# The output of a graph and LSTM block is turned by products with the identity that add up in PSUM, in place of an addition on GpSimd and a transpose

## Chip, cores and metric

One core of one Trainium2 chip. The metric is the device time of the whole kernel in microseconds, the median over several runs; lower is better. Five engines work beside one another, each with its own queue, and wait for each other on semaphores: PE (TensorE), DVE (VectorE), ACT (ScalarE), POOL (GpSimd) and SP (SyncE, which here only starts transfers).

## The reference, cut to what matters

The input x has 64 batches of 128 rows (times) by 128 features, in float32. Two blocks follow one another. The first runs two graph convolutions and then, for p = 1 to 4, an LSTM over windows of p rows; the last hidden state of each window replaces the last row of that window in h. Its result h is added to x. The second block normalises x, multiplies by the normalised graph and by two linear layers with batch norm.

```python
h = jnp.maximum(_layernorm(x, axis=-1), 0.0)
x = x + _L0_gnn_ref(h, adj, ...)     # two convolutions, then for p in 1..4:
    ...
        wins = h[:, :nw * p, :].reshape(Bv * nw, p, Hd)
        last = _lstm_last(Wih[p - 1], Whh[p - 1], bih[p - 1], bhh[p - 1], wins)
        h = h.at[:, idx, :].set(last.reshape(Bv, nw, Hd))
h = jnp.maximum(_layernorm(x, axis=-1), 0.0)
x = x + _L1_gnn_ref(h, adj, ...)     # A_hat @ h, linear, batch norm, relu, linear, batch norm
```

## The kernel before

**Tiles.** A tile is 4 batches; there are 16, numbered 0 to 15. `X` holds x with time on the partitions, 512 columns a tile. The hidden state is kept the other way round, features on the partitions, and in two parts that add up to it: `h_hi`, of a type that PE multiplies in one pass (float32r), and the remainder `h_lo`. Both are laid out as tile, time, batch, so the values of one batch of a tile lie at every fourth element. A product with weights is three products (L895 to L897): high by high, low by high, high by low.

**LSTM jobs.** The batches are cut into 8 groups of two tiles. A job is one step of the LSTM of one p for one group. PE makes four gates by 24 products, ACT applies sigmoid or tanh (L493), POOL multiplies input and candidate gate (L443), DVE multiplies the forget gate with the cell (L773) and adds (L777), ACT takes the tanh of the cell (L508), DVE multiplies by the output gate (L752) and writes the high part (L759), and POOL subtracts to get the low part (L436). Jobs alternate between two sets of PSUM banks and of gate buffers.

**The closing loop.** The last step of p = 4 is done for groups 0 and 1 in the ordinary way. The other six jobs, groups 2 to 7, are interleaved with the start of the second block. `closing_loop` is run by PE, ACT, DVE and POOL alike. Iteration i (2 to 7) starts job i and then handles tiles n = 2i-4 and 2i-3; after the last job, a tail handles what is left. The work on tile n is skewed over several slots. In slot n:

- POOL adds the high and low part of tile n+1 into one of two buffers, `pre1` and `u2` (L455; the profile calls them pre and u). This is the gather. It is also the step that brings times of one batch together.
- PE turns tile n with four transposes, one a batch, into PSUM bank 4 (L970).
- DVE adds that bank to X (L817) and computes statistics: for tile n-1 the small operations on four columns (L622 to L635), for tile n `bn_stats` (L616).
- POOL computes the reciprocal root for tile n-1 (L386, L388), ACT normalises tile n-2 (L488), PE multiplies tile n-3 by the graph (L889), ACT copies it (L578), PE multiplies tile n-4 by the first linear layer in two halves (L960), ACT copies these to y (L569), and DVE takes the statistics of y for tile n-5 (L836).

PE's order in one iteration is: the 24 products of the job; then for each of the two tiles first linear (half 0), turn, graph, first linear (half 1). DVE's is: cell of job i (L773, L777); tile n: L817, small statistics, bn_stats, then the hidden state of job i (L752, L759), then y statistics; the second tile the same without the hidden state. Bank 4 is single: PE may turn tile n+1 only when L817 has read tile n (`x_added`).

The first iterations of `closing_loop` are written out for each engine, up to i = 4, and i = 5 to 7 are a hardware loop. A second stage of the kernel follows the closing loop: batch norm, the second linear layer, the turn back and the output. It has no part in the change.

Of the kernel before, what the change touches and what calls it, by code (L numbers as in the profile page):

```python
# [22 lines left out]
P = 128  # L23
NB = 64
TB = 4
NT = NB // TB
TC = TB * P
GB = 8
NG = NB // GB
# [39 lines left out]
def job_at(body, start, i, q):  # L69

    def counts(k):
        return (1, n_gates(k), n_gates(k) - 1, n_gates(k) - 3)
    each = [counts(k) for k, _, _ in body]
    at = [a + sum(e) * i + (e[0] if q else 0) for a, e in zip(start, zip(*each))]
    k, g0, dg = body[q]
    return Job(k, g0 + dg * i if dg else g0, q, *at)


def run_starts():

    at, out = [NT, 3 * NT, 2 * NT, 0], []
    for body, n in stage_runs():
        out.append((body, n, at))
        end = job_at(body, at, n, 0)
        at = [end.number, end.gates, end.ifg, end.full]
    return out, at


RUNS, LAST_START = run_starts()
# [9 lines left out]
def last_job(g):  # L99

    return Job(LAST, g, 0, *(a + e * (g - 2) for a, e in zip(LAST_START, (1, 4, 3, 1))))
# [14 lines left out]
def at_least(engine, sem, value):  # L116

    if isinstance(value, int) and value < 1:
        return
    engine.wait_ge(sem, value)  # L120


def gnn_kernel(nc, x, graph, gcn_b, lstm_w, lstm_b, lin1_w, lin2_w, vec1, vec2, out):
    f32, f32r = mybir.dt.float32, mybir.dt.float32r
    ACT, ALU, AX = mybir.ActivationFunctionType, mybir.AluOpType, mybir.AxisListType.X
    ds = bass.ds

    with ExitStack() as ctx:
        def sb(name, shape, dt=f32):
            return ctx.enter_context(nc.sbuf_tensor(name, shape, dt))  # L130

        def sem(name):
            return ctx.enter_context(nc.semaphore(name))
# [6 lines left out]
        h_hi = nc.alloc_sbuf_tensor_at("h_hi", [P, NT, P, TB], f32r, offset=base)  # L140
        h_lo = nc.alloc_sbuf_tensor_at("h_lo", [P, NT, P, TB], f32r, offset=base + HB)
# [3 lines left out]
        rec_hi = sb("rec_hi", [P, NG, GB * 64], f32r)  # L145
# [9 lines left out]
        pre1 = sb("pre1", [P, TB, P])  # L155
        h1 = sb("h1", [P, TB, P])
        u2 = sb("u2", [P, TB, P])
        h0_hi = rec_hi[:, NG - 1, :]
        h0_lo = rec_lo[:, NG - 1, :]
        hsum = (pre1, u2)  # L160
        agg2 = (agg[:], h1[:, :, :].rearrange("p b t -> p (b t)"))
        xn = c[:, NG - 1:NG, :]
        zt = gates[:, 0]
# [4 lines left out]
        ident = sb("ident", [P, P])  # L168
# [24 lines left out]
        ps = ctx.enter_context(nc.psum_tensor("ps", [P, 8, TC], f32))  # L193
# [7 lines left out]
        ident_ready = sem("ident_ready")  # L201
# [35 lines left out]
        hid_ready = sem("hid_ready")  # L237
        hid_hi_ready = sem("hid_hi_ready")
        hid_lo_ready = sem("hid_lo_ready")
        hsum_ready = sem("hsum_ready")  # L240
        back_done = sem("back_done")
        x_added = sem("x_added")
        lin1_done = sem("lin1_done")
# [17 lines left out]
        def windows(p):  # L261
            return P // p
# [13 lines left out]
        def tile_of(h, t):  # L276
            return h[:, ds(t, 1), :, :]
# [6 lines left out]

            return columns.rearrange("p (o t b) -> p o t b", o=1, b=TB)

        def by_batch(tile):

            return tile.rearrange("p o t b -> p o b t")

        def skewed_loop(engine, body, n_stages, lead=0):

            for i in range(n_stages):
                body(i, 0, i)
            with engine.Fori(n_stages, NT) as i:
                body(i, 0, n_stages - 1)
            for i in range(NT, NT + n_stages - 1):
                body(i, i - NT + 1, n_stages - 1)  # L300

        def lstm_slots(engine, slot):

            prev = None
            for body, n, start in RUNS:
                def pair(i, prev):
                    for q in range(2):
                        job = job_at(body, start, i, q)  # L310
                        slot(job, prev, (body, n))
                        prev = job
                pair(0, prev)
                if n > 1:
                    with engine.Fori(1, n) as i:
                        pair(i, job_at(body, start, i - 1, 1))
                prev = job_at(body, start, n - 1, 1)
            return prev
# [3 lines left out]

            return job.number - 1 if isinstance(job.g, int) and job.g == 2 else job.number

        def closing_loop(early, tile, engine, n_stages):

            def iteration(i):  # L330
                early(last_job(i))
                for u in range(2):
                    n = 2 * i - 4 + u
                    tile(n, u, 0, min(n, n_stages - 1) if isinstance(n, int) else n_stages - 1, last_job(i))
            peeled = 2 + (n_stages + 1) // 2
            for i in range(2, peeled):
                iteration(i)
            with engine.Fori(peeled, NG) as i:
                iteration(i)
            for n in range(2 * NG - 4, NT + n_stages - 1):  # L340
                tile(n, n % 2, max(0, n - NT + 1), n_stages - 1, None)

# [31 lines left out]
        def _(pool):  # L374
# [51 lines left out]
            def low_part(job):  # L426
                (p, s), g, q = STAGES[job.k], job.g, job.q
                n = GB * windows(p)
                pool.wait_ge(hid_hi_ready, job.number + 1)
                if s < p - 1:  # L430
                    lo_at, hi_at = rec_lo[:, ds(g, 1), 0:n], rec_hi[:, ds(g, 1), 0:n]
                    hid = gates[:, q, O_:O_ + 1, 0:n]
                else:
                    lo_at, hi_at = positions(h_lo, g, p, s), positions(h_hi, g, p, s)
                    hid = as_positions(gates[:, q, O_, 0:n], p)
                nc.gpsimd.tensor_tensor(lo_at, hid, hi_at.bitcast(f32), ALU.subtract).then_inc(hid_lo_ready, 1)  # L436
                if job.k == LAST:
                    pool.wait_ge(hid_lo_ready, job.number + 1)
# [12 lines left out]
            prev = lstm_slots(pool, slot)  # L451


            def gather(t, u):
                nc.gpsimd.tensor_tensor(hsum[u][:, None, :, :], by_batch(tile_of(h_hi, t).bitcast(f32)),  # L455
                                        by_batch(tile_of(h_lo, t).bitcast(f32)), ALU.add).then_inc(hsum_ready, 1)

            def rstd_and_gather(n, u, first, last, job):
                if first == 0 and not (isinstance(n, int) and n + 1 >= NT):
                    at_least(pool, back_done, n)  # L460
                    gather(n + 1, 1 - u)
                if isinstance(n, int) and n == 0:
                    low_part(prev)
                if job and u == 1:
                    low_part(job)
                if first <= 1 <= last:
                    layernorm_rstd(NT + n - 1, f_ready)
            gather(0, 0)
            closing_loop(input_gate, rstd_and_gather, pool, 2)

            for j in range(H1 + 1):
                pool.wait_ge(bn_var, j + 1)
# [4 lines left out]
        def _(act):  # L477
# [27 lines left out]
            def tanh_cell(job):  # L505
                n, g, q = GB * windows(STAGES[job.k][0]), job.g, job.q
                act.wait_ge(c_ready, job.number + 1)
                nc.scalar.activation(gates[:, q, G_:G_ + 1, 0:n], c[:, ds(g, 1), 0:n], ACT.Tanh).then_inc(tanh_ready, 1)  # L508
# [51 lines left out]
            def slot(job, prev, run):  # L560
                if prev:
                    lstm_gates(job, job.number - 1, prev)
            tanh_cell(lstm_slots(act, slot))


            def aggregate(n, u, first, last, job):
# [312 lines left out]
        def _(pe):  # L879
# [75 lines left out]
            def aggregate(n, u, first, last, job):  # L955
                def first_linear(k):
                    t = n - 4
                    pe.wait_ge(agg_ready, NT + t + 1)
                    at_least(pe, y_ready, H1 * (t - 1) + k + 1)
                    nc.tensor.matmul(ps[:, 6 + k, :], lin1_sb[:, k * P:(k + 1) * P], agg2[u],  # L960
                                     start=True, stop=True).then_inc(lin1_done, 1)
                if last >= 4:
                    first_linear(0)
                if first == 0:
                    if isinstance(n, int) and n == 0:
                        pe.wait_ge(o_ready, LAST_START[0])
                    pe.wait_ge(hsum_ready, n + 1)
                    at_least(pe, x_added, n)
                    for b in range(TB):
                        m = nc.tensor.transpose(ps[:, 4, b * P:(b + 1) * P], hsum[u][:, b, :], ident[:])  # L970
                    m.then_inc(back_done, 1)
                if first <= 3 <= last:
                    pe.wait_ge(f_ready, NT + n - 3 + 1)
                    at_least(pe, agg_ready, NT + n - 3)
                    data_times(5, f_in, ahatT[:], agg_done)
                if last >= 4:
                    first_linear(1)
            closing_loop(last_products, aggregate, pe, 5)

            def second_linear(t, q):  # L980
                at_least(pe, z_stats, t - 1)
# [54 lines left out]
```

## Time and profile before

| | us |
|---|---|
| median of 3 runs | 480.16 (479.71 to 480.79) |
| the profiled execution, its own time | 481.05 |
| its span in the profile | 479.1 |
| busy in the span: PE, DVE, ACT, POOL | 416.2, 361.9, 327.5, 249.3 |
| mean granted TensorE clock | 0.959 |

The span is what the trace covers; the time of the profiled execution lies some 2 us above it. Busy shares are over the whole span, so over stages with different limits. The change acts from about 327 us, where the closing loop starts, to about 412 us, where the last tile is added to X. In the timelines, a row that ends in brackets gives the idle time before the instruction and what ended it; a row may stand for several instructions (x4), and then its duration is that of all of them. A matmul row's duration includes its latency, so that rows overlap: what one product costs in a stream is the distance between starts.

### The profile page before, as it was taken

The page shows a single profiled execution, that of the slowest core. Times are in us where ns is not written, and L with a number is a line of the kernel's source. Part 1 is how long each engine was busy: PE and PEld are TensorE (multiplying, and loading weights), DVE is VectorE, ACT ScalarE, POOL GpSimd, SP SyncE. Part 2 cuts the span into 40 slices and gives each one's busy share as a digit, 9 for nine tenths or more (in the row PEclk, how much of TensorE's full clock was granted, in tenths as well). Part 3 has the DMA queues.
Part 4 walks back from the last instruction along what each step waited for, and adds up shares of the span by engine and source line. Part 5 has one row for each costly group of instructions (what it writes and reads, how often), then busy time and mean ns, then how long its engine had stood idle before and what let it go on. Part 6 is the DMA issues. An engine that isn't in the chain of part 4 may idle for free.

```text
span 479.1 us, 8817 instructions
## 1 busy us (share of the span) xinstructions
PE 416.2 (87%) x2315; PEld 335.9 (70%) x2315; DVE 361.9 (76%) x866; ACT 327.5 (68%) x643; POOL 249.3 (52%) x250
## 2 busy tenths in 40 slices
PE   2687999998889999889999989996698897869965
PEld 1475888786668877789998889995675564423334
DVE  5989799854377777777776677778889999956766
ACT  1376688788986666766776776774367777869535
POOL 2546566745564656545654456557677777400000
PEclk9988899999999999999999999999689999979989
DMA  8700000000000000000000000000000000000007
GB/s 272 289 1 0 1 0 0 0 0 1 1 0 0 0 2 1 0 0 1 1 1 0 0 2 1 1 2 0 1 1 1 1 0 1 0 0 1 0 37 314
DMA packets 3625, 11.20 MB, mean 23 GB/s; under 512 B 784, under 2 KB 1168, under 8 KB 3216
## 3 DMA queue, kind: packets, MB, share of 16 engines
q1 hardware_dynamic: 3600, 10.90, 6.0%
q8 instruction: 11, 0.18, 0.2%
q14 instruction: 14, 0.11, 0.1%
HBM read 6.71 MB, written 4.19 MB: 23 GB/s over the span
## 4 chain that ended last, share of the span: by engine, by line
DVE 31%; PE 25%; issue 19%; ACT 14%; POOL 7%; DMA 1%; DVEq 1%; ACTq 1%; POOLq 1%; SPq 0%
PE ps L895 7%; PE ps L897 6%; PE ps L896 6%; ACT gates L493 5%; DVE c L777 5%; DVE gates L752 4%; POOL gates L443 3%; DVE gates L773 3%; PE ps L889 3%; ACT gates L508 3%; DVE st L616 2%; DVE X L817 2%; DVE half L622 2%; DVE c L642 2%; DVE st L836 1%
## 5 line engine op out<-in xcount | busy, mean ns | idle before, releaser
L493 ACT ACTIVATE gates<-ps,lstm_bias 128x256 f32<-128x256 f32 (+2 forms) x312 | 159.4, 561 | 21.0 <-PE ps L897 17.9
L895 PE MATMUL ps<-h_hi,w_hi 128*128 (+3 forms) x264 | 88.0, 334 | 9.2 <-ACT gates L493 9.0
L895 PE MATMUL ps<-rec_hi,w_hi 128*128 (+3 forms) x240 | 81.7, 340 | 8.4 <-DVE rec_lo L713 8.4
L897 PE MATMUL ps<-h_hi,w_lo 128*128 (+3 forms) x264 | 84.2, 319 | 0.0
L896 PE MATMUL ps<-h_lo,w_hi 128*128 (+3 forms) x264 | 84.1, 319 | 0.0
L752 DVE TENSOR_TENSOR gates<-gates 128x336 f32<-128x336 f32 (+2 forms) x72 | 46.0, 638 | 47.9 <-ACT gates L508 47.9
L897 PE MATMUL ps<-rec_hi,w_lo 128*128 (+3 forms) x240 | 80.2, 334 | 0.0
L896 PE MATMUL ps<-rec_lo,w_hi 128*128 (+3 forms) x240 | 80.0, 333 | 0.0
L508 ACT ACTIVATE gates<-c 128x336 f32 (+5 forms) x72 | 35.2, 489 | 58.6 <-DVE c L777 52.2
L436 POOL TENSOR_TENSOR rec_lo<-gates,rec_hi 128x256 f32 (+5 forms) x48 | 49.6, 1034 | 42.2 <-DVE rec_hi L756 42.2
L895 PEld LDWEIGHTS ps<-h_hi,w_hi 128*128 128x128 f32 x264 | 50.9, 193 | 17.3 <-issue 11.5
L895 PEld LDWEIGHTS ps<-rec_hi,w_hi 128*128 128x128 f32 x240 | 46.3, 193 | 13.6 <-issue 5.6
L777 DVE TENSOR_TENSOR c<-gates 128x256 f32 (+5 forms) x48 | 53.8, 1120 | 2.3 <-POOL gates L443 0.7
L896 PEld LDWEIGHTS ps<-h_lo,w_hi 128*128 128x128 f32 x264 | 50.9, 193 | 3.4 <-issue 1.0
L897 PEld LDWEIGHTS ps<-h_hi,w_lo 128*128 128x128 f32 x264 | 50.6, 192 | 2.5
L443 POOL TENSOR_TENSOR gates<-gates 128x256 f32<-128x256 f32 (+2 forms) x48 | 49.3, 1026 | 5.8 <-ACT gates L493 5.0
L386 POOL TENSOR_TENSOR rstd<-var_eps,mhalf 128x4 f32<-128x4 f32 x32 | 32.5, 1015 | 34.6 <-DVE var_eps L635 19.4
L897 PEld LDWEIGHTS ps<-rec_hi,w_lo 128*128 128x128 f32 x240 | 46.4, 193 | 3.6
L896 PEld LDWEIGHTS ps<-rec_lo,w_hi 128*128 128x128 f32 x240 | 46.5, 194 | 2.9
L436 POOL TENSOR_TENSOR h_lo<-gates,h_hi 128x512 f32 (+5 forms) x24 | 25.8, 1074 | 39.7 <-DVE h_hi L759 39.7
L408 POOL TENSOR_TENSOR gates<-gates 128x512 f32<-128x512 f32 x16 | 20.5, 1283 | 32.2 <-ACT gates L493 32.2
L984 PE MATMUL ps<-y,lin_sb 128*128 (+1 forms) x64 | 32.0, 656 | 3.5 <-ACT y L586 3.5
(94 smaller groups left out, 779.6 us busy)
## 6 DMA issues: line engine op xcount, KB each, us to landing
out<-X SPq DMA_DIRECT2D x6, 512.0 KB, 2.7
X<-x SPq DMA_DIRECT2D x2, 1024.0 KB, 14.0
c<-lstm_w SPq DMA_DIRECT2D x1, 1792.0 KB, 10.3
X<-x SPq DMA_DIRECT2D x3, 512.0 KB, 7.8
out<-X SPq DMA_DIRECT2D x4, 256.0 KB, 2.0
X<-x SPq DMA_DIRECT2D x2, 256.0 KB, 3.8
graph_sb<-graph SPq DMA_DIRECT2D x1, 256.0 KB, 2.9
lin_sb<-lin_w SPq DMA_DIRECT2D x2, 128.0 KB, 13.1
```

The source lines that it names most:

```text
L386: nc.gpsimd.tensor_tensor(rstd[:], var_eps[:], mhalf[:], ALU.pow).then_inc(rstd_done, 1)
L408: nc.gpsimd.tensor_tensor(cell1, gates[:, 1, I_, :], gates[:, 1, G_, :], ALU.mult).then_inc(c_ready, 1)
L436: nc.gpsimd.tensor_tensor(lo_at, hid, hi_at.bitcast(f32), ALU.subtract).then_inc(hid_lo_ready, 1)
L443: nc.gpsimd.tensor_tensor(gates[:, q, I_, 0:n], gates[:, q, I_, 0:n], gates[:, q, G_, 0:n], ALU.mult).then_inc(ig_ready, 1)
L493: nc.scalar.activation(dst, ps[:, k_bank, 0:n], func, bias=bias).then_inc(done, 1)
L508: nc.scalar.activation(gates[:, q, G_:G_ + 1, 0:n], c[:, ds(g, 1), 0:n], ACT.Tanh).then_inc(tanh_ready, 1)
L752: nc.vector.tensor_tensor(gates[:, q, O_, 0:n], gates[:, q, O_, 0:n], gates[:, q, G_, 0:n], ALU.mult).then_inc(hid_ready, 1)
L777: nc.vector.tensor_tensor(c_at, gates[:, q, F_:F_ + 1, 0:n], gates[:, q, I_:I_ + 1, 0:n], ALU.add).then_inc(c_ready, 1)
L895: nc.tensor.matmul(out_at, w_hi[:, m, w], hi, start=start, stop=False)
L896: nc.tensor.matmul(out_at, w_hi[:, m, w], lo, start=False, stop=False)
L897: return nc.tensor.matmul(out_at, w_lo[:, m, w], hi, start=False, stop=stop)
L984: m = nc.tensor.matmul(ps[:, q:q + 1, :], lin2_sb[:, k, :], y[:, k, ds(t, 1), :], start=(k == 0), stop=(k == H1 - 1))
```

## The change

POOL's gather goes away, with its semaphore and its two buffers' use. PE takes the two parts of h directly: for each batch of the tile it multiplies `h_hi` by the identity and then `h_lo` by the identity into the same PSUM columns, so that the sum forms there. The stationary operand is the part of h at every fourth element, and the moving one is the identity, 128 columns. The identity must have the type of the high part, so ACT makes a copy of it, `ident_r`, in columns of `rec_hi` that are out of use by then; it does so after the tanh of the last ordinary job, and PE waits for it before the closing loop. PE waits for the low part of the group (`hid_lo_ready`) where it waited for the gather. On PE alone the closing loop is written out in full, so that n is a constant in the new products.

```diff
+        ident_r = rec_hi[:, 0, TC - P:]
...
-        def closing_loop(early, tile, engine, n_stages):
+        def closing_loop(early, tile, engine, n_stages, unrolled=False):
...
-            peeled = 2 + (n_stages + 1) // 2
+            peeled = NG if unrolled else 2 + (n_stages + 1) // 2
             for i in range(2, peeled):
                 iteration(i)
-            with engine.Fori(peeled, NG) as i:
-                iteration(i)
+            if not unrolled:
+                with engine.Fori(peeled, NG) as i:
+                    iteration(i)
...
-            def gather(t, u):
-                nc.gpsimd.tensor_tensor(hsum[u][:, None, :, :], by_batch(tile_of(h_hi, t).bitcast(f32)),
-                                        by_batch(tile_of(h_lo, t).bitcast(f32)), ALU.add).then_inc(hsum_ready, 1)
-
-            def rstd_and_gather(n, u, first, last, job):
-                if first == 0 and not (isinstance(n, int) and n + 1 >= NT):
-                    at_least(pool, back_done, n)
-                    gather(n + 1, 1 - u)
+            def low_and_rstd(n, u, first, last, job):
...
-            gather(0, 0)
-            closing_loop(input_gate, rstd_and_gather, pool, 2)
+            closing_loop(input_gate, low_and_rstd, pool, 2)
...
             tanh_cell(lstm_slots(act, slot))
+            act.wait_ge(ident_ready, 2)
+            nc.scalar.activation(ident_r, ident[:], ACT.Copy).then_inc(ident_r_ready, 1)
...
-                    pe.wait_ge(hsum_ready, n + 1)
+                    pe.wait_ge(hid_lo_ready, LAST_START[0] - 1 + n // (GB // TB))
                     at_least(pe, x_added, n)
                     for b in range(TB):
-                        m = nc.tensor.transpose(ps[:, 4, b * P:(b + 1) * P], hsum[u][:, b, :], ident[:])
+                        out_at = ps[:, 4, b * P:(b + 1) * P]
+                        nc.tensor.matmul(out_at, h_hi[:, n, :, b], ident_r, start=True, stop=False)
+                        m = nc.tensor.matmul(out_at, h_lo[:, n, :, b], ident_r, start=False, stop=True)
                     m.then_inc(back_done, 1)
...
-            closing_loop(last_products, aggregate, pe, 5)
+            pe.wait_ge(ident_r_ready, 1)
+            closing_loop(last_products, aggregate, pe, 5, unrolled=True)
```

## Rows read from the trace of the kernel before

**Rows 1.** Windows: us; busy us (instructions) of PE, PEld, DVE, ACT, POOL; clock; DMA.

```profile
327.30:335.29 7.99, 3.67 (x30) 3.26 (x28) 7.30 (x9) 2.39 (x7) 7.14 (x7) 0.93 0.00 0
...
344.37:355.85 11.48, 10.44 (x53) 8.88 (x54) 9.93 (x29) 7.09 (x16) 8.17 (x8) 0.70 0.01 1
...
379.02:390.64 11.62, 10.03 (x54) 7.54 (x54) 11.00 (x33) 8.64 (x19) 8.23 (x8) 0.85 0.00 0
...
399.45:412.01 12.56, 9.54 (x48) 5.64 (x48) 12.25 (x44) 9.31 (x23) 9.42 (x9) 1.00 0.00 0
...
412.01:479.10 67.09, 52.74 (x168) 24.98 (x166) 45.45 (x95) 43.88 (x66) 4.08 (x7) 0.91 0.16 63
```

**Rows 2.** Timeline of DVE: start us, duration us, line, operation, tiles, idle before.

```profile
344.02 0.42 DVE L777 TENSOR_TENSOR c<-gates 128x256 f32<-128x256 f32 x1
...
372.56 0.53 DVE L622 TENSOR_TENSOR half<-st 128x4 f32<-128x4 f32 x1
...
376.89 2.21 DVE L777 TENSOR_TENSOR c<-gates 128x256 f32 x1
...
400.16 0.90 DVE L622 TENSOR_TENSOR half<-st 128x4 f32<-128x4 f32 x1
...
412.01 0.68 DVE L817 TENSOR_TENSOR X<-ps,X 128x512 f32<-128x512 f32 x1
...
415.45 0.15 DVE L622 TENSOR_TENSOR half<-st 128x4 f32<-128x4 f32 x1
```

**Rows 3.** Timeline of POOL, three of the sixteen gathers.

```profile
370.89 2.17 POOL L455 TENSOR_TENSOR pre<-h_hi,h_lo 128x512 f32 x1
...
376.53 2.29 POOL L455 TENSOR_TENSOR u<-h_hi,h_lo 128x512 f32 x1
...
398.90 2.14 POOL L455 TENSOR_TENSOR u<-h_hi,h_lo 128x512 f32<-128x512 f32 x1
```

**Rows 4.** Timeline of PE: group 2's first product, a product 24 earlier, one iteration.

```profile
324.45 0.28 PE L895 MATMUL ps<-h_hi,w_hi 128*128 128x256 f32 x1
...
327.32 0.28 PE L895 MATMUL ps<-h_hi,w_hi 128*128 128x256 f32 x1
...
362.65 1.02 PE L960 MATMUL ps<-agg,lin_sb 128*128 128x512 f32 x2
...
363.51 0.60 PE L970 MATMUL ps<-ident,pre 128*128 128x128 f32 x4
...
363.94 1.06 PE L889 MATMUL ps<-ahatT,f_in 128*128 128x128 f32 x8
...
364.84 1.02 PE L960 MATMUL ps<-agg,lin_sb 128*128 128x512 f32 x2
...
368.20 0.63 PE L970 MATMUL ps<-ident,u 128*128 128x128 f32 x4 [1.30 <-DVE X L817]
...
369.59 1.16 PE L889 MATMUL ps<-ahatT,f_in 128*128 128x128 f32 x8 [0.76 <-ACT f_in L488]
```

**Rows 5.** Timeline of PE: after a long wait, at half clock.

```profile
336.11 1.08 PE L970 MATMUL ps<-ident,u 128*128 128x128 f32 x4 [4.10 <-DVE X L817]
...
338.49 0.41 PE L896 MATMUL ps<-h_lo,w_hi 128*128 128x256 f32 x1
...
338.70 0.41 PE L897 MATMUL ps<-h_hi,w_lo 128*128 128x256 f32 x1
```

**Rows 6.** Timeline of PE: job products of 512 columns.

```profile
140.25 0.40 PE L895 MATMUL ps<-h_hi,w_hi 128*128 128x512 f32 x1
...
140.48 0.40 PE L896 MATMUL ps<-h_lo,w_hi 128*128 128x512 f32 x1
```

**Rows 7.** Page, costliest groups: xcount, busy us, mean ns, idle before.

```profile
L895 PEld LDWEIGHTS ps<-h_hi,w_hi 128*128 128x128 f32 x264 | 50.9, 193 | 17.3 <-issue 11.5
```

**Rows 8.** Timeline of ACT: tanh of job 1, first normalisation (four operations).

```profile
329.28 0.42 ACT L508 ACTIVATE gates<-c 128x256 f32<-128x256 f32 x1 [1.23 <-DVE c L777]
...
344.81 1.64 ACT L488 ACTIVATE f_in<-X,shift,rstd 128x128 f32<-128x128 f32 x4
```

More of the change, by code:

```diff
@@ L158, in gnn_kernel @@
         h0_hi = rec_hi[:, NG - 1, :]
+        ident_r = rec_hi[:, 0, TC - P:]
         h0_lo = rec_lo[:, NG - 1, :]
-        hsum = (pre1, u2)
         agg2 = (agg[:], h1[:, :, :].rearrange("p b t -> p (b t)"))
@@ L239, in gnn_kernel @@
         hid_lo_ready = sem("hid_lo_ready")
-        hsum_ready = sem("hsum_ready")
+        ident_r_ready = sem("ident_r_ready")
         back_done = sem("back_done")
@@ L285, in in_time @@
             return columns.rearrange("p (o t b) -> p o t b", o=1, b=TB)
-        def by_batch(tile):
-            return tile.rearrange("p o t b -> p o b t")
         def skewed_loop(engine, body, n_stages, lead=0):
```

## The prediction

> **What bounds the kernel now.** I read the page first, for the shares: DVE, PE and ACT are all busy for most of the span, which says little, since the change touches one stage. So I cut the closing part into stretches at each second addition of the block output (L817: tiles 0, 4, 10, 12, 15 begin at 335.29, 355.85, 390.64, 399.45 and 412.01) and read each engine in them [rows 1]. From tile 4 to tile 10 an iteration (two tiles and one LSTM job) takes 11.6 us; DVE is busy for 11.0 of them, PE for 10.0, ACT 8.6, POOL 8.2. From tile 12 to 15 DVE is busy 12.25 of 12.56. DVE sets the pace; PE is next, with some 2 us in hand.
>
> Then the timeline of DVE, to see what fills it [rows 2]. The addition L777 of 128x256 takes 0.42 us in one place and 2.21 in another; L622, on 4 columns, 0.15 us in one place, 0.53 and 0.90 elsewhere. Nothing about the operands differs. The timeline of POOL gives the reason [rows 3]: each long one overlaps a POOL gather (L455, about 2.2 us) and ends with it. The gather of 376.53 ends at 378.82, and L777, begun at 376.89, ends at 379.10; that of 370.89 ends at 373.06, L622 (372.56) at 373.09; that of 398.90 ends at 401.04, L622 (400.16) at 401.06. DVE operations that read PSUM, and bn_stats, keep their time beside a gather. So a two-input operation of DVE stands still until the gather is over. Per iteration that is 1.8 us on L777 (2.21 less 0.42) and 0.4 on L622 (0.53 less 0.15); per tile at the end 0.75 on L622.
>
> It is paid twice: a late L777 makes ACT's tanh and normalisation late, and PE then waits 1.30 us for L817 and 0.76 for f_in [rows 4]. Such waits also cost PE its clock. After 4.10 us of waiting the products of a job are 0.21 us apart, the level of 1.2 GHz, and not 0.12; the mean granted clock from tile 2 to 4 is 0.70, from 8 to 10 it is 0.85 [rows 1, 4, 5].
>
> **The change part by part.**
>
> *Removed: 16 POOL gathers.* POOL is not the bound, so their 35 us count only through DVE. Without them a tile with its two y statistics costs DVE 3.44 us, as the last one shows, L817 at 412.01 to the next L622 at 415.45 [rows 2]. In an iteration DVE has 11.0 us of work less 1.8 and 0.4: 8.8 [rows 1, 2], where the iteration took 11.6. DVE is no longer the bound.
>
> *Added to PE.* A tile was turned by 4 transposes; from the first of them to the next group 0.43 us [rows 4]. Now 8 products, each with 128 moving columns of the reduced type. The trace has none with so few columns. Nearest rows: the job products of 256 columns, 24 in 2.87 us, 0.12 each [rows 4]. Below: 512 columns take 0.23 [rows 6], and the line through both (0.11 for 256 columns) gives 0.065 for 128, if no weight load is in the way. Above: a full-precision product with 128 columns (L889, two records each, 4 products in 0.90 us), 0.225 [rows 4]. I take 0.12, as for the product of the same type with the same load: the load doesn't shrink with the moving columns, and its record, 193 ns on average [rows 7], is already longer than the spacing of the stream that hides it. So a tile costs PE 0.96, or 0.5 to 1.8, where it cost 0.43. That the stationary side is now read at every fourth element is unpriced; its bound is the same 0.225, its floor nothing.
>
> By the Trainium skill, TensorE: Matmul & The Clock Gate, section Back-to-back issue gap, a stream of load and product pairs at N=128 sustains about 81 ns each. No row here shows that; by it the sum below would be some 5 us lower (128 products, an estimate from that page).
>
> *PE as the new bound.* Its work in an iteration, by rows 4: 24 job products 2.9 and a start of 0.2; four first-linear products 0.86 each, 3.44 (0.86 from the row of one, L960 x2, to the next group); two groups of L889 at 0.9, 1.8; small gaps at changes of group, 0.3; two turns. With turns of 0.43 that is 9.5, and with the two waits 1.30 and 0.76 it is the 11.6 seen. With turns of 0.96 it is 10.5 and, DVE needing 8.8 and ACT 8.6, PE hardly waits.
>
> *The new wait.* PE now waits for the identity's copy ahead of the whole closing loop, so ahead of the job of group 2. ACT makes the copy after the tanh of job 1, which begins at 329.28; behind it the copy takes at most one of the four 128x128 activations of a tile, 1.64/4, about 0.4 [rows 8]. Ready at 330.1. Before, the 24 products began at 327.32 [rows 4]. They start 2.8 us later. Queued behind: all of PE's closing part. ACT and DVE now wait for these gates. The slack was there, though: after the products PE stood idle from about 332 until L817 of tile 0, held up by DVE operations that stood behind gathers: 4.10 us of waiting for L817 [rows 5].
>
> *The unrolled loop of PE* saves at most the start of three iterations (0.2 each) and costs instruction fetches; I take 0, bounds 1 either way.
>
> **The sum, as times of L817.** Group 2's products 330.1 to 333.0; turn of tile 0 to 334.2 (0.96 and 0.2 to the end); L817 of tile 0 at 334.3 (was 335.29). Turn of tile 1 after it, 335.1 to 336.1; products of group 3 336.1 to 339.0 at full clock; turn of tile 2, L817 at 340.2 (was 344.37). Turn of tile 3 340.9 to 342.0, L889 to 342.9, products of group 4 to 345.9, one first-linear, turn: L817 of tile 4 at 348.0 (was 355.85). Three iterations of 10.5: tile 10 at 379.5 (was 390.64). To tile 12 no job: PE 10.5 less 3.1 is 7.4, DVE 3.44 times two plus the last hidden state (two operations of the size of a short L777, 0.9 with their gap) is 7.8, which I take: 387.3 (was 399.45). Then three tiles at PE's 0.9 + 1.72 + 0.96 + 0.15 = 3.7: 398.4 (was 412.01). Behind lies nothing of the change: 67.09 us [rows 1]. That is 13.6 us less.
>
> One charge: PE now stands idle for 2.6 us from 327.5, and where it had waited long the clock was at half afterwards [rows 5]. There up to 17 of the group's products would cost 0.09 us more each [rows 5], 1.6 us. I charge it. Net 12.0 us. The profiled execution took 481.05, so 469.1; the median, 480.16, is 0.9 lower, and from it 468.2.
>
> **Rivals.**
>
> 1. *Turns are cheaper* (0.065 a product): 16 turns less 0.45 each, minus what DVE takes over as the bound (to tile 12 and beyond), about 5.5 us more: 462.7. For it: the line through 256 and 512 columns. Against: at 256 columns the spacing already lies above the column time.
>
> 2. *Turns cost the full-precision price* (the slower end). A product of 128 columns of this type at 0.225: the turn is 1.8, an iteration of PE 12.2, over the 11.6 of before; 128 products by 0.105 are 13.4 us. 480.16 - 12.0 + 13.4 = 481.6, slower by 0.3%. It decides from 0.21 us a product (12.0/128 + 0.12) upwards. At 0.213 (four columns' time for each at 2.4 GHz) it is no change. For it: no row shows the type below 256 columns, and the stationary side is strided. Against: in the stream of 256 columns a load of that length is hidden at 0.12.
>
> 3. *DVE's stretches aren't the gather's*: another POOL operation takes its place, since L436 and L443 also read two inputs. Then only order changes, PE's 8.5 us of extra turns lie in its 2 us per iteration of slack, and the time is 480. Against: three endings agree within 0.3 us with the gather's end, and the POOL operations that remain meet bn_stats or L817 once they start early.
>
> 4. *The start costs more*: copy later, clock low for groups 2 and 3 both, waits in each iteration that I don't see (0.5 each): 12.0 less 1.6, 2.5 and 1.9 leaves 6: 474.
>
> **How the numbers follow.** Forecast 0.60, rival 1 0.12, rival 2 0.14 (half of it near 0.213, no change, half slower), rival 3 0.04, rival 4 0.10. The forecast's own range: turns of 0.10 to 0.14 a product, with or without the clock's charge, 465.5 to 471.5. The range 464.5 to 476 takes in rival 4 and the dearer part of rival 1 (0.08 a product), and leaves out rivals 2 and 3, some 0.18. What the measurement can tell from no change is 0.2%, 1 us. Faster: 0.60 + 0.12 + 0.10, 0.82, and 0.02 from turns at 0.15 to 0.2; same 0.09; slower 0.07.
>
> **What would show it.** Right: L777 at 0.42 to 0.5 us in every iteration and no L622 over 0.3; PE without waits of over 0.5 us between tile 4 and tile 12, and L817 of tiles 4, 6, 8, 10 about 10.5 apart; the new products 0.12 us apart; the first job product of the closing loop near 330.1 and idle PE before it. Wrong: new products 0.2 us or more apart; long L777s that end with L436 or L443; a wait of PE for x_added in each iteration, which would mean that DVE still leads; the clock at half over more than one group.

## The result, and the profile after

The changed kernel is slower: 482.77 us (481.47 to 485.07, 12 runs) against 480.32 (12 runs), a ratio of 1.0053 with a 95% interval of 1.0033 to 1.0074. The forecast was 468.2 with a range up to 476.0. What came is rival 2, which had been given 0.14 and left outside the range.

The profiled execution took 482.73 us, its span is 480.9. The additions to X (L808, was L817) cut the closing loop as before. Windows of the changed kernel: tiles 2 to 4, 8 to 10, 12 to 15, and the part behind:

```profile
344.08:355.81 11.73, 10.89 (x52) 10.56 (x53) 6.12 (x28) 5.08 (x12) 3.93 (x6) 0.71 0.01 1
...
379.26:390.92 11.66, 11.66 (x66) 9.81 (x66) 8.36 (x32) 8.28 (x19) 4.09 (x6) 1.00 0.00 0
...
399.69:413.03 13.34, 13.34 (x62) 10.30 (x62) 10.35 (x43) 9.28 (x21) 3.62 (x7) 1.00 0.00 0
...
413.03:480.90 67.87, 53.53 (x178) 25.66 (x177) 45.47 (x94) 44.66 (x67) 4.10 (x8) 0.93 0.16 62
```

Against [rows 1] the engines have changed places. From tile 8 to tile 10 DVE is busy 8.36 us of 11.66, where it was busy 11.00 of 11.62, and PE is busy all the time, where it was 10.03. The clock is full, where it was 0.85 before, and still the iteration is no shorter. From tile 12 to 15 it is longer, 13.34 against 12.56.

DVE first. Timeline of DVE, after; the brackets give the idle time before an instruction and what ended it:

```profile
334.93 0.69 DVE L808 TENSOR_TENSOR X<-ps,X 128x512 f32<-128x512 f32 x1 [0.53 <-PE ps L963]
...
377.60 0.42 DVE L768 TENSOR_TENSOR c<-gates 128x256 f32 x1 [0.69 <-POOL gates L440]
...
379.26 0.69 DVE L808 TENSOR_TENSOR X<-ps,X 128x512 f32 x1 [1.23 <-PE ps L963]
...
400.41 0.17 DVE L613 TENSOR_TENSOR half<-st 128x4 f32<-128x4 f32 x1
...
413.03 0.69 DVE L808 TENSOR_TENSOR X<-ps,X 128x512 f32<-128x512 f32 x1 [0.90 <-PE ps L963]
```

The long stretches are gone: the small L613 (was L622) takes 0.17 us in the places where it took 0.53 and 0.90 in [rows 2], the addition to the cell L768 (was L777) takes 0.42 (2.21 before). But DVE now stands idle until PE has turned the tile. In the whole stretch from tile 4 to 15 this wait comes to 10.2 us, from the table of waits:

```profile
DVE X L808 <- PE ps L963: 10.2, 9, 1.8
```

What PE does meanwhile, a turn in its timeline between the first linear layer (L951, was L960) and the graph (L880, was L889), and the load records of the new products (shortest, median, longest in ns):

```profile
364.72 1.02 PE L951 MATMUL ps<-agg,lin_sb 128*128 128x512 f32 x2
...
365.64 0.40 PE L963 MATMUL ps<-rec_hi,h_lo 128*128 128x128 f32 x1
...
365.87 0.40 PE L962 MATMUL ps<-rec_hi,h_hi 128*128 128x128 f32 x1
...
367.27 1.11 PE L880 MATMUL ps<-ahatT,f_in 128*128 128x128 f32 x8
```

```profile
L962 PEld LDWEIGHTS ps<-rec_hi,h_hi x64: 308/329/332, 332.8 to 412.3; 128*128 128x128 f32 x64
```

The products stand 0.233 us apart, at full clock; eight such distances are 1.87 us, where four transposes took 0.43 [rows 4]. Their load records have a median of 329 ns, where a job product's load has 193 [rows 7]. Not all of it is added, though: from the first linear layer to the graph it is 2.55 us (364.72 to 367.27), where it was 1.29 (362.65 to 363.94 in [rows 4]). So a turn costs 1.26 us more there, two an iteration are 2.5, and the 2.1 us for which PE waited in an iteration before are used up and passed.

The start, by the same timeline, with ACT's copy of the identity:

```profile
327.91 0.42 ACT L497 ACTIVATE gates<-c 128x256 f32<-128x256 f32 x1 [1.22 <-DVE c L768]
...
328.23 0.29 ACT L554 ACTIVATE rec_hi<-ident 128x128 fp32r<-128x128 f32 x1
```

```profile
328.62 0.55 PE L886 MATMUL ps<-h_hi,w_hi 128*128 128x256 f32 x1 [2.51 <-issue]
...
329.40 0.41 PE L886 MATMUL ps<-rec_hi,w_hi 128*128 128x256 f32 x1
...
329.61 0.41 PE L887 MATMUL ps<-rec_lo,w_hi 128*128 128x256 f32 x1
```

The copy ends at 328.52, PE's first job product comes at 328.62, 2.5 us after the last one. The products are 0.21 us apart at first, so the clock had fallen in that gap. It is low again for most of the next group's products:

```profile
339.20 0.41 PE L887 MATMUL ps<-rec_lo,w_hi 128*128 128x256 f32 x1
...
339.41 0.41 PE L888 MATMUL ps<-rec_hi,w_lo 128*128 128x256 f32 x1
```

From the cell addition of job 1 (328.41 before, 327.05 after) to L817/L808 of tile 0 it was 6.9 us and is 7.9; from there to tile 4 20.6 and 20.9; to tile 10 34.8 and 35.1; to tile 15 21.4 and 22.1. Together 2.4 us. That this is also the difference of the medians is partly luck: in these two executions the part ahead of the loop is 1.4 us shorter in the changed kernel and the part behind it 0.8 longer, though nothing was changed there. Over all profiles of this case the cell addition of job 1 begins between 325.9 and 328.6 us, and the part behind tile 15 takes 66.5 to 68.8 us, so a difference of one or two us between two single executions proves little.

### The profile page after: what moved, and what is told of

Its sections match the earlier page's. It is cut to its first block, busy times and chain, and to the rows that moved or that the text cites. A ratio compares the mean times of both kernels' runs of the same rounds, so it can differ in the third digit from the quotient of the medians.

```text
span 480.9 us, 8880 instructions
## 1 busy us (share of the span) xinstructions
PE 432.2 (90%) x2379; PEld 358.5 (75%) x2379; DVE 340.9 (71%) x866; ACT 326.3 (68%) x644; POOL 215.1 (45%) x234
## 4 chain that ended last, share of the span: by engine, by line
PE 41%; DVE 19%; issue 16%; ACT 14%; POOL 6%; DMA 1%; ACTq 1%; DVEq 1%; POOLq 1%; SPq 0%
PE ps L886 8%; PE ps L888 7%; PE ps L887 7%; PE ps L880 6%; ACT gates L482 5%; PE ps L951 5%; DVE c L768 4%; POOL gates L440 3%; PE ps L963 3%; DVE gates L743 3%; PE ps L962 3%; ACT gates L497 2%; DVE gates L764 2%; PE ps L992 1%; DVE c L633 1%
## 5 line engine op out<-in xcount | busy, mean ns | idle before, releaser
L743 DVE TENSOR_TENSOR gates<-gates 128x336 f32<-128x336 f32 (+2 forms) x72 | 44.3, 616 | 47.8 <-ACT gates L497 47.8
L433 POOL TENSOR_TENSOR rec_lo<-gates,rec_hi 128x256 f32 (+5 forms) x48 | 49.6, 1034 | 42.2 <-DVE rec_hi L747 42.2
L497 ACT ACTIVATE gates<-c 128x336 f32 (+5 forms) x72 | 35.1, 487 | 48.6 <-DVE c L768 42.0
L886 PEld LDWEIGHTS ps<-rec_hi,w_hi 128*128 128x128 f32 x240 | 46.6, 194 | 13.3 <-issue 5.6
L440 POOL TENSOR_TENSOR gates<-gates 128x256 f32<-128x256 f32 (+2 forms) x48 | 49.6, 1033 | 10.5 <-ACT gates L482 9.6
L768 DVE TENSOR_TENSOR c<-gates 128x256 f32 (+5 forms) x48 | 46.2, 962 | 3.6 <-POOL gates L440 2.1
L433 POOL TENSOR_TENSOR h_lo<-gates,h_hi 128x512 f32 (+5 forms) x24 | 25.5, 1062 | 42.9 <-DVE h_hi L750 42.7
L978 PE MATMUL ps<-y,lin_sb 128*128 (+1 forms) x64 | 31.0, 636 | 3.5 <-ACT y L577 3.5
## 6 DMA issues: line engine op xcount, KB each, us to landing
c<-lstm_w SPq DMA_DIRECT2D x1, 1792.0 KB, 10.1
```

The costliest lines, as they stand in the source:

```text
L440: nc.gpsimd.tensor_tensor(gates[:, q, I_, 0:n], gates[:, q, I_, 0:n], gates[:, q, G_, 0:n], ALU.mult).then_inc(ig_ready, 1)
L743: nc.vector.tensor_tensor(gates[:, q, O_, 0:n], gates[:, q, O_, 0:n], gates[:, q, G_, 0:n], ALU.mult).then_inc(hid_ready, 1)
L768: nc.vector.tensor_tensor(c_at, gates[:, q, F_:F_ + 1, 0:n], gates[:, q, I_:I_ + 1, 0:n], ALU.add).then_inc(c_ready, 1)
L886: nc.tensor.matmul(out_at, w_hi[:, m, w], hi, start=start, stop=False)
L978: m = nc.tensor.matmul(ps[:, q:q + 1, :], lin2_sb[:, k, :], y[:, k, ds(t, 1), :], start=(k == 0), stop=(k == H1 - 1))
```

## The experiments

The kernels whose name begins with a_ change only how the tile is turned and leave the rest of the changed kernel as it is; in those with another order of elements, and in those that turn the high part alone, X gets something else than the reference's sum, and only the time counts.

**What makes the product slow: the step of the stationary operand, or the narrow moving one?** a_dense:

```diff
-   nc.tensor.matmul(out_at, h_hi[:, n, :, b], ident_r, start=True, stop=False)
+   nc.tensor.matmul(out_at, h_hi[:, n, :, :].rearrange("p t b -> p (t b)")[:, b * P:(b + 1) * P], ident_r, ...)
    (h_lo the same)
```

> Changed kernel, but the stationary operand of each of the 8 products is 128 neighbouring elements of the same tile instead of every fourth one, so the block output that is added to X has its times and batches mixed up. The new products stand 0.233 us apart in the changed kernel, and their load records are 330 ns where those of the job products are 193. Theory S (the load of every fourth element is what is slow): load records fall to about 190 ns, products to about 0.12 us apart, an iteration to 10.5 us, the time to about 470 us. Theory N (a product of this type with only 128 moving columns is slow by itself): products stay 0.23 apart and the time 482.8.

469.44 us, ratio to the kernel before 0.9766 (0.9711 to 0.9820). Load records, the start of two products and the windows from tile 8 to 10 and 12 to 15:

```profile
L962 PEld LDWEIGHTS ps<-rec_hi,h_hi x64: 186/192/192, 333.5 to 398.4; 128*128 128x128 f32 x64
```

```profile
359.77 0.27 PE L963 MATMUL ps<-rec_hi,h_lo 128*128 128x128 f32 x1
...
359.88 0.28 PE L962 MATMUL ps<-rec_hi,h_hi 128*128 128x128 f32 x1
```

```profile
370.89:380.93 10.04, 10.04 (x66) 7.93 (x66) 8.30 (x33) 8.28 (x19) 4.09 (x6) 1.00 0.00 0
...
388.88:399.24 10.36, 10.36 (x58) 6.96 (x58) 10.05 (x44) 9.20 (x21) 3.26 (x6) 1.00 0.00 0
```

With neighbouring elements the same product takes 0.11 us, its load 192 ns, and an iteration is 10.04 us. Theory S holds.

a_wide is the reverse: the step stays, the moving operand is 256 wide.

```diff
-   out_at = ps[:, 4, b * P:(b + 1) * P]
+   out_at = ps[:, 4, b // 2 * 2 * P:(b // 2 + 1) * 2 * P]
    (both products move rec_hi[:, 0, TC - 2 * P:] in place of ident_r)
```

> Changed kernel, but each product moves 256 columns (the 128 ahead of the identity and the identity), so it writes two batches' columns, of which one set is of no use. The stationary operand is still every fourth element. Theory S: the load sets the pace, so products stay 0.23 us apart, time 482 to 484. Theory N: from 256 columns on the type costs 0.12 as in the job products, so this is faster than the changed kernel although each product does twice the columns: about 470 us.

481.89 us, 1.0041 (1.0016 to 1.0067). Timeline of PE:

```profile
361.99 0.40 PE L963 MATMUL ps<-rec_hi,h_hi 128*128 128x256 f32 x1
...
362.22 0.40 PE L964 MATMUL ps<-rec_hi,h_lo 128*128 128x256 f32 x1
```

Still 0.23 apart, with twice the columns, which a job product streams in 0.12. The narrow moving operand has no part in it; the load alone sets the pace.

**How the price grows with the step.** Three kernels, each run once, take every second, third and eighth element (`[..., off::2]`, `::3`, `::8` in place of `[:, b]`; for the eighth, over the two tiles of the group).

> a_dense with the stationary operand at every second element instead of neighbouring ones; the order in the block output is mixed up. How does the load's price grow with the step? If any step costs the whole price, load records of 330 ns and products 0.23 us apart, as at every fourth; if it grows with the step, records near 240 ns and products 0.14 to 0.17 apart; if a step of 8 bytes is free, 192 ns and 0.11.

> a_dense with the stationary operand at every third element; the order in the block output is mixed up. Every second element cost 198 ns a load record and 0.12 us a product, every fourth 330 ns and 0.233. If the price steps up as soon as the step passes 8 bytes, records are about 330 ns; if it grows with the step from there on, about 265 ns and 0.17 us a product.

> Changed kernel, but the stationary operand is every eighth element over the two tiles of the group; the order in the block output is mixed up. Steps of 4, 8, 12 and 16 bytes cost 0.111, 0.12, 0.175 and 0.233 us a product. Theory L (the load pays for each 16-byte line that it touches, and is hidden from two elements a line on): every eighth element touches 128 lines, as every fourth does, so records stay at 330 ns, products 0.233 apart and the time near 482.8 us. Theory D (it pays for the distance it covers, 14.6 ns for each byte of step): 0.47 us a product, 3.7 us a turn, over 500 us.

Load records of a_step2, a_step3 and a_step8 in this order, then two products of each:

```profile
L962 PEld LDWEIGHTS ps<-rec_hi,h_hi x64: 193/198/201, 333.3 to 397.5; 128*128 128x128 f32 x64
```

```profile
L962 PEld LDWEIGHTS ps<-rec_hi,h_hi x64: 251/262/329, 332.1 to 402.3; 128*128 128x128 f32 x64
```

```profile
L962 PEld LDWEIGHTS ps<-rec_hi,h_hi x64: 312/337/339, 334.2 to 415.1; 128*128 128x128 f32 x64
```

```profile
362.40 0.28 PE L963 MATMUL ps<-rec_hi,h_lo 128*128 128x128 f32 x1
...
362.52 0.28 PE L962 MATMUL ps<-rec_hi,h_hi 128*128 128x128 f32 x1
```

```profile
364.17 0.34 PE L962 MATMUL ps<-rec_hi,h_hi 128*128 128x128 f32 x1
...
364.34 0.34 PE L963 MATMUL ps<-rec_hi,h_lo 128*128 128x128 f32 x1
```

```profile
361.97 0.40 PE L962 MATMUL ps<-rec_hi,h_hi 128*128 128x128 f32 x1
...
362.21 0.40 PE L963 MATMUL ps<-rec_hi,h_lo 128*128 128x128 f32 x1
```

| step, bytes | load record, ns | products apart, us | time, us |
|---|---|---|---|
| 4 (a_dense) | 192 | 0.11 | 469.4 |
| 8 | 198 | 0.12 | 467.3, one run |
| 12 | 262 | 0.175 | 472.8, one run |
| 16 (the change) | 329 | 0.233 | 482.8 |
| 32 | 337 | 0.24 | 485.2, one run; the kernel before beside it 483.3 |

The price doesn't follow the distance: 32 bytes cost what 16 do, so theory D falls. It goes with the number of 16-byte pieces that the 128 elements touch: 128 at steps of 16 and 32 bytes, 96 at 12, 64 at 8. 0.233 times 96/128 is 0.175, as measured; 64/128 gives 0.117, which already lies beside the 0.11 of the neighbouring elements. The Trainium skill, Advanced Engine Details and Errata, section Memory Cachelines, says that SBUF has 16-byte lines, that at least two accesses to a line are needed to hide its latency, and that how far one may step depends on the type. These runs of the reduced type agree with it: nearly free at two elements a line, dearer below. They don't tell the pieces from a price that grows with the step up to 16 bytes and stays there. Pairs of neighbours 32 bytes apart (a_pairs), with half the pieces over the same distance, would have told them apart; that run has no result.

**What the removal of the gathers is worth, and what a transpose pays for the step.** a_turn_dense and a_turn_strided turn h_hi by 4 transposes of the full type, of neighbouring and of every fourth element, and leave h_lo out:

```diff
-   nc.tensor.matmul(out_at, h_hi[:, n, :, b], ident_r, start=True, stop=False)
-   m = nc.tensor.matmul(out_at, h_lo[:, n, :, b], ident_r, start=False, stop=True)
+   m = nc.tensor.transpose(out_at, h_hi[:, n, :, b].bitcast(f32), ident[:])     # a_turn_strided
```

> Changed kernel, but a tile is turned by 4 transposes of 128 neighbouring elements of h_hi: the low part is left out and the order mixed up. It is the changed kernel with the old price on TensorE (0.43 us a tile), and asks what the removal of the gathers alone is worth. By the prediction's chain DVE then leads with 8.8 us an iteration and TensorE needs 9.5: 463 to 467 us. If the rest of the closing loop has a bound that I don't see, it stays above 472.

> Changed kernel, but a tile is turned by 4 transposes (full type) of h_hi alone, read at every fourth element; the low part is left out of the block output. Theory S: the strided load is slow here too, transposes 0.2 us or more apart where the kernel before had 0.11, about 0.9 us a tile. Theory N: 0.11 apart, 0.45 us a tile. Time in either case under the kernel before: about 469 (S) or 467 (N).

466.96 us, 0.9735 (0.9693 to 0.9778), and 466.52, 0.9745 (0.9703 to 0.9786). Load records of a_turn_dense and a_turn_strided:

```profile
L962 PEld LDWEIGHTS ps<-ident,h_hi x64: 137/141/146, 333.5 to 397.1; 128*128 128x128 f32 x64
```

```profile
L962 PEld LDWEIGHTS ps<-ident,h_hi x64: 196/208/221, 333.3 to 395.4; 128*128 128x128 f32 x64
```

A transpose pays for the step too, 208 ns for 141, but that still hides: in a stream it is 0.12 us for 0.11, and the times don't differ. Theory S had expected 0.2 us a transpose, and that part of it was wrong: it is the load of the reduced type that the step pushes past 0.2. Both read the same elements, so the pieces alone don't set the price; why the type or the mode matters these runs don't show. And the removal of the gathers at the old price of a turn, with the new wait left in, is worth 2.6%. An iteration is 9.6 us there, by the additions to X, where DVE's work was put at 8.8 and PE's at 9.5.

**A version.** If full-type transposes bear the step, and they add up in PSUM as products do, both parts can be turned by them. The identity is then read as it is, without a copy and its wait.

```diff
-   nc.tensor.matmul(out_at, h_hi[:, n, :, b], ident_r, start=True, stop=False)
-   m = nc.tensor.matmul(out_at, h_lo[:, n, :, b], ident_r, start=False, stop=True)
+   nc.tensor.matmul(out_at, h_hi[:, n, :, b].bitcast(f32), ident[:], is_transpose=True, start=True, stop=False)
+   m = nc.tensor.matmul(out_at, h_lo[:, n, :, b].bitcast(f32), ident[:], is_transpose=True, start=False, stop=True)
...
-   nc.scalar.activation(ident_r, ident[:], ACT.Copy).then_inc(ident_r_ready, 1)
...
-   pe.wait_ge(ident_r_ready, 1)
```

> A version. Both parts are turned by full-type transposes at every fourth element, the low part's transpose adding to the high part's in PSUM: 8 transposes in place of 8 reduced-type products. They read the identity as it is, so its copy and TensorE's wait for it go. A strided transpose stood about 0.12 us from the next in a_turn_strided, so a tile costs 0.95 us and an iteration 10.0 as in a_dense (469.4 us); the start without the wait takes off up to 2.5 us: 467. Rival: only the transpose into fresh PSUM is fast and the adding one is not (0.2 or more), then 474 or above; or the wait was never on the path, then 469.5.

464.71 us, 0.9690 (0.9641 to 0.9738): faster than both kernels, and it leaves nothing out. Timelines of PE and of DVE (tiles 8 and 10):

```profile
355.50 0.28 PE L958 MATMUL ps<-ident,h_hi 128*128 128x128 f32 x1
...
355.62 0.28 PE L959 MATMUL ps<-ident,h_lo 128*128 128x128 f32 x1
...
355.74 0.28 PE L958 MATMUL ps<-ident,h_hi 128*128 128x128 f32 x1
```

```profile
366.62 0.69 DVE L804 TENSOR_TENSOR X<-ps,X 128x512 f32 x1 [0.47 <-PE ps L959]
...
376.73 0.69 DVE L804 TENSOR_TENSOR X<-ps,X 128x512 f32 x1 [0.48 <-PE ps L959]
```

Products 0.12 apart, the adding ones too; iterations of 10.1 us.

b_turn_plus_product turns only the high part so and leaves the low part a reduced-type product:

```diff
-   nc.tensor.matmul(out_at, h_hi[:, n, :, b], ident_r, start=True, stop=False)
+   nc.tensor.matmul(out_at, h_hi[:, n, :, b].bitcast(f32), ident[:], is_transpose=True, start=True, stop=False)
```

> Changed kernel with only the high part turned by full-type transposes; the low part is still a reduced-type product added to it. If the price hangs on the type of each load alone, a tile costs 4 times (0.12 + 0.23) = 1.4 us, an iteration of TensorE 10.9, and the time lies halfway between the changed kernel and one with two transposes: about 475. If one slow load among fast ones is hidden behind its neighbour, a tile costs about 1.0 and the time is below 472.

474.18 us, 0.9858 (0.9822 to 0.9894). Timeline of PE:

```profile
361.20 0.35 PE L962 MATMUL ps<-ident,h_hi 128*128 128x128 f32 x1
...
361.31 0.41 PE L963 MATMUL ps<-rec_hi,h_lo 128*128 128x128 f32 x1
...
361.55 0.35 PE L962 MATMUL ps<-ident,h_hi 128*128 128x128 f32 x1
```

A pair takes 0.35 us, 0.12 and 0.23 together. Each load pays by its own type, and a fast neighbour hides nothing.

**The wait ahead of the loop.** b_late_wait moves it behind the products of group 2:

```diff
-            pe.wait_ge(ident_r_ready, 1)
             closing_loop(last_products, aggregate, pe, 5, unrolled=True)
...
                     if isinstance(n, int) and n == 0:
                         pe.wait_ge(o_ready, LAST_START[0])
+                        pe.wait_ge(ident_r_ready, 1)
```

> Changed kernel, with the wait for the identity's copy moved from ahead of the closing loop to just ahead of the first turn, behind the 24 products of group 2's job. If the wait ahead of the loop costs what the prediction's first step says, tile 0 is added 2 to 3 us earlier, and as TensorE is busy without a gap from there on, the whole kernel is 2 to 3 us faster than the changed one: 480. If the slack behind tile 0 hides it, no difference: 482.8.

479.78 us, 0.9997 (0.9972 to 1.0022): 3.0 us less than the changed kernel, and no longer slower than the one before. Tile 0's addition in DVE's timeline:

```profile
332.31 0.68 DVE L808 TENSOR_TENSOR X<-ps,X 128x512 f32<-128x512 f32 x1
```

That is 4.2 us behind the cell addition of job 1 (328.14), where it was 7.9. In the profiled executions the gain has grown to 6.2 us at tile 4 (22.6 us behind the cell addition, where it was 28.8), and from tile 4 to 15 both take 57.2. Some 2 us of it are lost again ahead of the loop and behind it, where the two kernels don't differ; between the medians 3.0 remain.

b_two_turns is the version with copy and wait left in:

> b_two_turns_no_wait (464.7 us) with the identity's copy and TensorE's wait for it left in, as in the changed kernel. b_late_wait was 3 us faster than the changed kernel, so the wait costs 3 us when TensorE leads: 467.5. If with the cheap turn DVE or ACT lead in places and hide it, under 466.

471.03 us, 0.9806 (0.9788 to 0.9825): 6.3 us more than without copy and wait, twice what was expected. In the two profiled executions, cell addition of job 1 to tile 4 is 22.1 us with them and 19.2 without: 2.8 us. From tile 4 to 15 they are alike (48.7 and 48.4). The other 2.5 us lie ahead of the loop (1.3) and behind it (1.2), where the two kernels don't differ. The two kernels were also measured on different chips, with the kernel before at 480.5 and 480.2 beside them. So only the 2.8 us are seen to come from the wait; whether the rest is chance, the chip or an effect of the copy, these runs don't say.

before_wait_unrolled adds to the kernel before only the copy, the wait and PE's written-out loop (the diff of the change without its parts on the gather and the products):

> The kernel before, with its gathers on GpSimd and its 4 transposes, plus only the identity's copy, TensorE's wait for it and the written-out loop of TensorE. If these two parts alone cost what the change lost at its start, this is 1 to 3 us slower than the kernel before: 482. If they are hidden by the gathers' stalls, as the prediction had it, it is the same: 480.

481.65 us, 1.0024 (0.9995 to 1.0052): at most half a per cent, and not told from nothing. Tile 0 is at

```profile
333.80 0.68 DVE L822 TENSOR_TENSOR X<-ps,X 128x512 f32<-128x512 f32 x1
```

which is 7.2 us behind the cell addition (326.62), against 6.9 before. With the gathers in place the wait is nearly hidden, as the prediction had it; once they are gone, it isn't.

## Why the prediction was wrong

**The step that failed** is the price of a turn, in the part *Added to PE*: "I take 0.12, as for the product of the same type with the same load", and beside it the stationary side read at every fourth element, called unpriced. It measured 0.233 at every fourth element, even above the bound of 0.225 from L889. It was not the same load: a job product loads neighbouring weights, and the argument that the load doesn't change with the moving columns, true by a_wide, said nothing of the step. With neighbouring elements the product is 0.111, so the rest of the term was right. Rival 2 had the mechanism named ("the stationary side is strided") and was given only 0.14, since the stream of 256 columns was held against it, whose loads have no step. The rule of the Trainium skill on lines, cited above, spoke against the change and was not weighed.

**The clean test of the other steps is a_dense**, which is what the prediction described:

| | predicted | a_dense | changed kernel |
|---|---|---|---|
| cell addition of job 1 | 328.4 | 327.6 | 327.1 |
| tile 0 | 334.3 | 334.6 | 334.9 |
| tile 2 | 340.2 | 341.4 | 344.1 |
| tile 4 | 348.0 | 350.7 | 355.8 |
| tile 10 | 379.5 | 380.9 | 390.9 |
| tile 12 | 387.3 | 388.9 | 399.7 |
| tile 15 | 398.4 | 399.2 | 413.0 |
| time, us | 468.2 | 469.4 | 482.8 |

These times of the prediction don't hold its charge of 1.6 us for the clock. That 469.4 lies so near 468.2 is partly luck. From the cell addition to tile 0 the prediction had 5.9 and the charge, 7.5 us, and a_dense took 7.1. From tile 0 to 4 it had 13.7 and it was 16.1, from tile 4 to 15 it had 50.4 and it was 48.5. Behind tile 15, where nothing was changed, a_dense took 68.5 and not 67.1, and its loop began 0.9 earlier. The step that was too short is *L817 of tile 2 at 340.2*, right behind the turn. DVE adds the cell first, and for that it waits for the gates. Timelines of DVE and PE, a_dense:

```profile
341.08 0.43 DVE L768 TENSOR_TENSOR c<-gates 128x256 f32<-128x256 f32 x1 [1.32 <-POOL gates L440]
...
341.42 0.68 DVE L808 TENSOR_TENSOR X<-ps,X 128x512 f32<-128x512 f32 x1
...
342.25 0.30 PE L962 MATMUL ps<-rec_hi,h_hi 128*128 128x128 f32 x1 [1.97 <-DVE X L808]
```

The last product of the turn had begun at 340.01. PE then waits 1.97 us, and the next job products (345.85, 346.06) are 0.21 us apart.

- *DVE's stretches come from the gathers*: right in the main. The long ones vanish with them, in all kernels without a gather, while L433 and L440 remain on POOL; what remains is small (L613 0.26 and 0.32 us beside L433 at 347.79 and 360.99 of the changed kernel). Rival 3 falls.
- *PE as the new bound*, 10.5 us an iteration: right in kind, 10.04 in a_dense, as I had the turn at 0.96 and it is 0.89, and the gaps a little too large. With the measured price (a turn of 1.87 less 0.43, 1.44) the same sum gives 9.5 + 2 x 1.44 = 12.4, where 11.66 was measured. With the 1.26 us that a turn adds between the first linear layer and the graph it gives 12.0. In a_dense that stretch is 1.70 us (378.90 to 380.60), 0.85 less than in the changed kernel, which is 7 times 0.122 and not 8 times, as if the first slow load of a turn were hidden.
- *Iterations of DVE*, 8.8 us: 8.3 in a_dense. The reading of rows missed a second stretch: in the kernel before, L624, behind L622, is long too, and it ends with POOL's low part L436, which came behind the gather. Timelines of DVE and POOL, before:

```profile
373.09 0.71 DVE L624 TENSOR_TENSOR half<-st 128x4 f32<-128x4 f32 x1
...
373.02 0.75 POOL L436 TENSOR_TENSOR h_lo<-gates,h_hi 128x256 f32 x1
```

Elsewhere it takes 0.16 (at 412.87), 0.55 less, which is about the rest. So rival 3 had something: an operation of POOL other than the gather holds DVE as well. It was not tried apart.

- *The new wait*: its place and length were right (PE idle for 2.5 us, expected 2.6 to 2.8), and the clock fell there, as charged. It was also low in groups 3 and 4 of the changed kernel (products 0.21 us apart at 339.20 and 349.28), which the prediction had named as a sign of being wrong and its sum, with group 3 at full clock, did not hold; in a_dense group 3 has the full clock. That a slack behind tile 0 pays for it held for the kernel before (before_wait_unrolled), but not for the changed one: b_late_wait gets 3 us back. The sum had it inside the times of L817, so the total stands.
- *The forecast's own range* has a slip: 0.02 us either way on 128 products are 2.6 us and the clock's charge is 1.6, which gives 464.0 to 470.8 and not 465.5 to 471.5. Nothing hangs on it.
- *Rival 2's sum* was 481.6, 1.2 us under the result. It added 13.4 us for the turns, and the changed kernel is 13.3 slower than a_dense, but the sizes are lucky: it had 8 products a turn at 0.105 more, and the rows show 7 at 0.122. Its turning point of 0.21 us a product lies where the runs allow it: the kernels with products at 0.23 or more are level with the one before or slower, those at 0.175 (a_step3, and b_turn_plus_product in the mean) are faster.
- *The unrolled loop*: not measured apart; but from tile 4 to 10, most of which the kernel before does in the hardware loop, before_wait_unrolled takes 34.78 us and the kernel before 34.79. It neither costs nor saves there, where PE has slack.

## What to carry to other kernels

To move work onto TensorE, price the load of the stationary operand by its step, and not the product by its columns: look in the trace for a load record with that step and that type, and if there is none, measure one before anything else. An engine that is not the bound can still cost time by holding another one up: some 35 us of additions on GpSimd cost the kernel 13. DVE stood still beside them, and PE waited for their sums; the runs don't take the two apart. When an operand can't be laid out otherwise, try the type or the mode of the instruction that reads it; here the same bits went through a full-type transpose at half the price and added up as well.

## What was not expected of the hardware

- A reduced-type (float32r) load with one element in each 16 bytes takes 329 ns for 192, and a stream of such products 0.233 us each for 0.111, whether 128 or 256 columns are moved. At two elements in 16 bytes it is nearly free (198 ns and 0.12 us).
- A full-type transpose at the same step: load 208 ns for 141, and 0.12 us each in a stream.
- The slow loads didn't change with the clock, in the one stretch that shows it: between 346 and 347 us of the changed kernel, where the granted clock is 0.50, the products are 0.23 us apart as at full clock, while the job products behind them are 0.21 apart and not 0.12. Timeline of PE, changed kernel:

```profile
346.12 0.43 PE L963 MATMUL ps<-rec_hi,h_lo 128*128 128x128 f32 x1
...
346.35 0.43 PE L962 MATMUL ps<-rec_hi,h_hi 128*128 128x128 f32 x1
...
349.28 0.41 PE L886 MATMUL ps<-rec_hi,w_hi 128*128 128x256 f32 x1
...
349.49 0.41 PE L887 MATMUL ps<-rec_lo,w_hi 128*128 128x256 f32 x1
```

- Transposes of float32 add up in PSUM with start=False, at the price of those into fresh PSUM: the adding ones stand 0.12 us apart like the others.
